# Four stages of a decoder on one core: block ends between stages against a shared memory map with work begun one stage early

### Which function is being tuned?

```python
x = _layernorm(x + _L0_attn_ref(x, w_qkv, w_out))                    # softmax attention, 16 heads of 128
x = _layernorm(x + _L0_xattn_ref(x, ctx, Wq, Wg, bg, Wkv, Wo))       # linear cross attention, 16 heads of 32, gated
x = _layernorm(x + _L0_ffn_ref(x, Wr, br, W1, W2))                   # 16 blocks of 128, the top 4 per token kept
x = _layernorm(x + _L1_attn_ref(x, Wq, Wk, Wv, Wo, gamma, beta))     # squared scores of normed heads, causal
x = _layernorm(x + _L1_xattn_ref(16, 128, 512, w, u, x, ctx))        # WKV recurrence over 128 positions
x = _layernorm(x + _L1_ffn_ref(x, W_g, W_u, W_d))                    # quantised rows, ternary weights, 2048 hidden
...
# in _L0_ffn_ref: every block is computed and then masked
prob = softmax(xf @ Wr.T + br); _, idx = top_k(prob, 4); mask = zeros.at[rows, idx].set(1.0)
h = gelu(einsum('nf,ibf->nib', xf, W1b), approximate=False) * mask[:, :, None]
y = einsum('nib,fib->nf', h, W2b)
# in _L1_attn_ref: q and k of each head go through a LayerNorm of (x * gamma + beta)
attn = where(tril, einsum('bqhd,bkhd->bhqk', q * D ** -0.5, k) ** 2, 0)
o = einsum('bhqk,bkhd->bqhd', attn, v) / (attn.sum(-1) + EPS)
```

### Which lines change?

One map of SBUF (25 units of 8,192 bytes a partition and a rest) holds the tiles of all stages, so that those of the following stage lie where the running one has none that are still used; the eight PSUM banks are one tensor. The identity is made once. Each stage is now five functions, one an engine, and a table `ahead` of pieces that the stage before it calls: the loads, high and low parts of the first weights and tokens, the first turns, in c the whole routing of its first group, and in d the folding of gamma into the weights. Stage a has a block; b, c and d share one, and a last short block clears semaphores. The last LayerNorm of b and its store run inside the first group of c. In d the decay tables are made during its first group. The loop over groups in c is unrolled in full, and the last two groups of a are written out apart. The diff, with changes of indentation alone left out (an unchanged line keeps its old indentation):

```diff
-def stage_memory(nc, ctx, held):
...
+UNIT = 8192
+UNITS = 25
+SPACE = UNITS * UNIT + 8000
 
 
-    used = []
+ACC_AT, STAGING_AT = (0, 4 * UNIT), 4 * UNIT
+B_KEYS_AT = (8 * UNIT, 10 * UNIT)
+B_SMALL_AT = (UNITS * UNIT, UNITS * UNIT + 1088)
+D_EARLY_AT, C_KEPT_AT = UNITS * UNIT + 4576, UNITS * UNIT + 5216
...
+class Memory:
 
-    return sb, sem, used
+
+    def __init__(self, nc, base):
+        self.nc, self.base, self.taken = nc, base, []
+
+    def free(self, at, size):
+        return at + size <= SPACE and all(at + size <= lo or hi <= at for lo, hi in self.taken)
+
+    def __call__(self, name, shape, dt=F32, at=None, start=0):
+        size = -(-math.prod(shape[1:]) * (2 if dt == BF16 else 4) // 32) * 32
+        if at is None:
+            at = min(place for place in [start] + [hi for lo, hi in self.taken if hi >= start] if self.free(place, size))
+        assert self.free(at, size), name
+        self.taken.append((at, at + size))
+        return self.over(name, shape, dt, at)
+
+    def over(self, name, shape, dt, at):
+        return self.nc.alloc_sbuf_tensor_at(name, shape, dt, offset=self.base + at)
...
+class Semaphores:
+
+
+    def __init__(self, nc):
+        self.nc, self.held, self.used = nc, ExitStack(), []
+
+    def __call__(self, name):
+        self.used.append(self.held.enter_context(self.nc.semaphore(name)))
+        return self.used[-1]
+
...
+        next_tokens(GROUPS - 1, TG - 1)
+        sp.wait_ge(w_split, GROUPS * 4 * KT)
+        cross.ahead["loads"](sp)
+        sp.wait_ge(xT_split, GROUPS * TG * KT)
+        cross.ahead["value_weights_load"](sp)
...
+                    if left == 1 and j == 1:
+                        cross.ahead["context_highs"](act)
+                    if left == 1 and j >= 2:
+                        cross.ahead["key_highs"](act, (2 * j - 4, 2 * j - 3))
...
+                if last:
+                    act.wait_ge(v_done, GROUPS * TG * TB + 1)
+                    cross.ahead["value_highs"](act)
...
+            if left == 1:
+                dve.wait_ge(added, ((GROUPS - 1) * TG + 2) * TB)
+                cross.ahead["statistics"](dve)
...
+                if left == 0 and j < HG - 1:
+                    cross.ahead["key_lows"](dve, (2 * j - 2, 2 * j - 1))
+            if left == 0:
+                cross.ahead["norm_in"](dve)
...
+    def value_weights_load(sp):
+        sp.dma_start(w_raw[V][:], w_dram[V]).then_inc(w_loaded[V], 16)
+
...
+    def lows(gps):
+        ln_in.power_step(gps, 0)
+        context_low(gps, 0)
+        for kt in range(KT):
+            gps.wait_ge(w_high, V * KT + kt + 1)
+            gps.tensor_tensor(w_l[V][:, kt], w_raw[V][:, kt], w_h[V][:, kt].bitcast(F32), ALU.subtract).then_inc(w_split, 1)
...
+    def last_statistics(dve):
+        dve.wait_ge(added, TG * TB + TB)
+        ln_out.statistics(dve, lambda i: acc[:, (TG - 1) * TB + i], TG - 1)
+
+    def last_power(gps):
+        ln_out.power_step(gps, TG - 1)
+
+    def last_rows(dve):
+        dve.wait_ge(ln_out.rstd_ready, TG)
+        for i in range(TB):
+            ln_out.apply(dve, acc[:, (TG - 1) * TB + i], acc[:, (TG - 1) * TB + i], i).then_inc(x1_ready, 1)
+
+    def last_store(sp):
+        sp.wait_ge(x1_ready, TG * TB)
+        sp.dma_start(x1_dram[TG - 1], acc[:, (TG - 1) * TB:TG * TB]).then_inc(x1_stored, 16)
+        sp.wait_ge(x1_stored, TG * 16)
+
+    def sync(sp, old, ffn):
+        for c in (Q, G, O):
...
+                ffn.ahead["weight_lows"](gps, range(4))
...
+                if not more:
+                    ffn.ahead["weight_lows"](gps, (4 + m,))
+                    if m == 1:
+                        ffn.ahead["scratch_free"](gps)
+            if more:
...
+                if not more:
+                    if i == 0:
+                        ffn.ahead["turned_highs"](act, (2, 3))
+                    if i == 2:
+                        ffn.ahead["logit_bias"](act)
+                    if i == 3:
+                        ffn.ahead["exps"](act)
                 if more:
...
+                if not more:
+                    if m == 0:
+                        ffn.ahead["store_mask"](act)
+                        ffn.ahead["weight_highs"](act, range(4))
+                    if m == 2:
+                        ffn.ahead["load_mask"](act)
+                    if m >= 2:
+                        ffn.ahead["weight_highs"](act, (2 * m, 2 * m + 1))
                 a_highs(KT - 1)
...
+                if not more:
+                    if i == 0:
+                        ffn.ahead["turned_lows"](dve)
+                    if i == 3:
+                        ffn.ahead["shift"](dve)
+                        ffn.ahead["choose"](dve)
                     if more and i == 2:
...
+                if not more:
+                    if i == 0:
+                        ffn.ahead["turns"](pe, (0, 1))
+                    if i == 2:
+                        ffn.ahead["logits"](pe)
+                    if i == 3:
+                        ffn.ahead["logits_back"](pe)
                     if i == 0:
...
-def groups(eng, body):
+def groups(body):
 
-    body(0, True, True)
-    with eng.Fori(1, TG - 1) as t:
-        body(t, False, True)
-    body(TG - 1, False, False)
+    for t in range(TG):
+        body(t, t == 0, t + 1 < TG)
 
...
+    def turned_lows(dve):
 
+        dve.wait_ge(cross.ahead["stored"], 32)
             dve.wait_ge(ident_ready, 2)
             dve.tensor_copy(identb[:], ident[:]).then_inc(identb_ready, 1)
             dve.wait_ge(wr_high, 1)
...
+                if first and i == 0:
+                    cross.ahead["last_statistics"](dve)
+                if first and i == 1:
+                    cross.ahead["last_rows"](dve)
...
+        for n in range(FIRST_PIECES, NC * 4):
+            if n == 16:
+                cross.ahead["last_store"](sp)
+            if n == 24:
+                sp.wait_ge(cross.ahead["stored"], TG * 16)
+            piece(sp, n)
...
+        sp.wait_ge(cleared, 1)
+        powered.ahead["loads"](sp)
+        store(TG - 1)
+        sp.wait_ge(x2_stored, TG * 16)
...
+    def loads(sp):
+        sp.wait_ge(ffn.ahead["xT_done"], TG * KT)
             sp.dma_start(xs[:], x2_dram[0]).then_inc(S["xs_loaded"], 16)
-            sp.dma_start(w_raw[0], w_dram[V]).then_inc(w_loaded[0], 16)
-            sp.dma_start(w_raw[1], w_dram[Q]).then_inc(w_loaded[1], 16)
             sp.dma_start(gamma[:], gamma_dram.rearrange("(a n) -> a n", a=1).broadcast_to([P, HD])).then_inc(S["small_loaded"], 16)
             sp.dma_start(beta_row[:], beta_dram.rearrange("(a n) -> a n", a=1).broadcast_to([P, HD])).then_inc(S["small_loaded"], 16)
             for j in range(4):
                 sp.dma_start(beta[j * HD:(j + 1) * HD], beta_dram.rearrange("(n a) -> n a", a=1)).then_inc(S["small_loaded"], 16)
-            sp.dma_start(wu[:], wu_dram).then_inc(S["small_loaded"], 16)
-            sp.dma_start(ramp[:], w_row_dram.rearrange("(a n) -> a n", a=1).broadcast_to([P, D])).then_inc(S["small_loaded"], 16)
-            for c in (K, O):
+
+        sp.wait_ge(ffn.ahead["h_done"], (TG - 1) * NB + 4)
+        for c in range(4):
+            if c >= K:
...
+    def w_highs(act, c, kts):
+
+        act.wait_ge(ffn.ahead["h_done"], (TG - 1) * NB + (6, 8, 10, 12)[c])
+        if c in (Q, K):
+            act.wait_ge(S["w_fold"], 2 + 4 * c)
+        else:
+            act.wait_ge(w_loaded[c], 16)
+        for kt in kts:
+            act.activation(w_h[c][:, kt], w_raw[c][:, kt], ACT.Copy).then_inc(S["w_high"], 1)
+
+    def scalar_ahead(act, i):
+        if i in TURN_AT:
+            xT_high(act, 0, TURN_AT.index(i))
+        if i in SPLIT_AT:
+            c, half = divmod(SPLIT_AT.index(i), 2)
+            w_highs(act, c, (2 * half, 2 * half + 1))
+
...
+    def vector_ahead(dve, i):
+        if i in TURN_AT:
+            xT_low(dve, 0, TURN_AT.index(i))
+        if i == 4:
+            head_mean_of_beta(dve)
+        for c in (Q, K):
+            if i in FOLD_AT[c]:
+                fold(dve, c, FOLD_AT[c].index(i))
+        if i in SPLIT_AT:
+            c, half = divmod(SPLIT_AT.index(i), 2)
+            w_lows(dve, c, (2 * half, 2 * half + 1))
...
+    def tensor_ahead(pe, i):
+        if i in TURN_AT:
+            turns(pe, 0, (TURN_AT.index(i),))
...
+        dve.wait_ge(ffn.ahead["stored"], TG * 16)
...
-    held = [ExitStack() for _ in range(4)]
-    with nc.sbuf_tensor("acc", [P, TG * TB, D], F32) as acc:
-        used = self_attention(nc, x_dram, xT_dram, w_attn_dram, acc, held[0])
-        used = linear_cross_attention(nc, ctxT_dram, w_cross_dram, bg_dram, acc, x1_dram, held[1], used)
-        held[0].close()
-    used = blockwise_ffn(nc, w_ffn_dram, wr_dram, br_dram, x1_dram, x2_dram, held[2], used)
-    held[1].close()
-    powered_wkv_ternary(nc, x2_dram, ctxT_dram, w_powered_dram, gamma_dram, beta_dram, wu_dram, w_row_dram, w_ternary_dram, x4_dram, out_dram, held[3], used)
-    held[2].close()
-    held[3].close()
...
+        with nc.Block() as block:
```

(222 more changed lines are left out.)

3569 lines of the change are left out of this document (1794 added, 1775 removed), and 10 rows, old and new, of the table slots.

### Where does the old version spend its time?

How to read it: one execution, slowest core, us unless ns; L and a number is a source line. 1 busy time by engine, 2 the same in 40 slices (tenths; PEclk the granted TensorE clock), 3 DMA queues, 4 the chain that set the end, 5 groups by cost and what they waited for, 6 DMA issues and landing times. The chain is left out here.

```text
span 2210.9 us, 29440 instructions
## 1 busy us (share of the span) xinstructions
PE 2059.4 (93%) x11179; PEld 1644.1 (74%) x11200; DVE 1073.2 (49%) x1815; ACT 849.0 (38%) x1706; POOL 428.3 (19%) x359
## 2 busy tenths in 40 slices
PE   8999999999999998799996899999959999899997
PEld 6888888888888887678875678888747777655664
DVE  2333333333333333677666533322255778989763
ACT  4333433343343333422221432222234554687443
POOL 3000300030012000212101122222212432344432
PEclk9999999999999999899998999999979999899999
DMA  4002000200110001210101422101031002260001
GB/s 190 19 19 95 19 21 29 102 19 19 44 70 19 19 19 45 89 39 1 38 19 58 145 94 86 53 24 67 10 147 50 23 18 82 110 214 35 20 20 38
DMA packets 25920, 123.12 MB, mean 56 GB/s; under 512 B 3632, under 2 KB 3696, under 8 KB 14576
## 3 DMA queue, kind: packets, MB, share of 16 engines
q1 hardware_dynamic: 23408, 113.59, 14.1%
q10 hardware_dynamic: 2432, 8.46, 1.2%
HBM read 107.29 MB, written 14.75 MB: 55 GB/s over the span
## 5 line engine op out<-in xcount | busy, mean ns | idle before, releaser
L59 PE MATMUL a_ring<-a_xT_h,a_w_h 128*128 128x512 f32 x512 | 208.5, 407 | 4.7 <-POOL a_w_l L155 3.0
L247 DVE COPY a_kT<-a_ring 128x512 f32<-128x512 f32 x64 | 44.3, 692 | 331.2 <-PE a_ring L61 315.1
L61 PE MATMUL a_ring<-a_xT_h,a_w_l 128*128 128x512 f32 x512 | 200.3, 391 | 0.0
L60 PE MATMUL a_ring<-a_xT_l,a_w_h 128*128 128x512 f32 x512 | 199.9, 390 | 0.0
L155 POOL TENSOR_TENSOR a_w_l<-a_w_raw,a_w_h 128x512 fp32r<-128x512 f32 x64 | 81.0, 1309 | 594.0 <-ACT a_w_h L161 593.9
L1088 DVE TENSOR_TENSOR c_act_m<-c_act_f,c_mask_rows 128x512 f32<-128x512 f32 x64 | 44.3, 692 | 223.2 <-ACT c_act_f L977 217.9
L920 POOL TENSOR_TENSOR c_act_l<-c_act_m,c_act_h 128x512 fp32r<-128x512 f32 x64 | 82.7, 1293 | 293.1 <-ACT c_act_h L979 293.1
L190 ACT ACTIVATE a_probs<-a_ps_s,a_negmax 128x128 f32<-128x128 f32 x256 | 90.7, 366 | 94.5 <-DVE a_negmax L254 94.5
L205 ACT ACTIVATE a_v<-a_ring 128x512 f32<-128x512 f32 x64 | 38.0, 598 | 219.1 <-PE a_ring L61 216.7
L1520 POOL TENSOR_TENSOR d_oT_l<-d_inv_o,d_oT_h 128x512 fp32r<-128x512 f32 x64 | 88.7, 1386 | 155.3 <-ACT d_oT_h L1666 155.1
L59 PEld LDWEIGHTS a_ring<-a_xT_h,a_w_h 128*128 128x128 f32 x512 | 96.4, 188 | 23.5 <-POOL a_w_l L155 6.8
(11 more groups left out here) (368 smaller groups left out, 5209.5 us busy)
## 6 DMA issues: line engine op xcount, KB each, us to landing
a_xT_raw<-in_xT_dram SPq DMA_DIRECT2D x16, 1024.0 KB, 4.9
a_w_raw<-in_w_attn_dram SPq DMA_DIRECT2D x12, 1024.0 KB, 9.9
f_raw<-in_w_ternary_dram SPq DMA_DIRECT2D x12, 1024.0 KB, 4.9
c_res<-in_w_ffn_dram SPq DMA_DIRECT2D x32, 256.0 KB, 3.2
c_mask_rows<-c_mask_dram ACTq DMA_DIRECT2D x16, 512.0 KB, 3.6
a_w_raw<-in_w_attn_dram SPq DMA_DIRECT2D x16, 256.0 KB, 6.1
acc<-in_x_dram SPq DMA_DIRECT2D x1, 4096.0 KB, 20.8
b_c_raw<-in_ctxT_dram SPq DMA_DIRECT2D x4, 1024.0 KB, 6.1
```

The source lines that it names most:

```text
L59: nc.tensor.matmul(out, st_h, mv_h, start=first, stop=False)
L60: nc.tensor.matmul(out, st_h, mv_l, start=False, stop=False)
L61: return nc.tensor.matmul(out, st_l, mv_h, start=False, stop=last)
L247: dve.tensor_copy(kT[:, j % 2], ring[2 * (j % 2) + 1][:]).then_inc(k_ready, 1)
```

### How long did it take before?

| what | value |
|---|---|
| time, median of 3 runs | 2217.53 us (2215.59 to 2218.33) |
| the profiled execution: its own time / its span | 2212.66 us / 2210.9 us |
| busy, of the span | PE 2059.4, PEld 1644.1, VectorE (DVE) 1073.2, ScalarE (ACT) 849.0, GpSimd (POOL) 428.3 us |
| mean granted TensorE clock | 0.971 |
| last matmul of stage a ends / first DMA of stage b is issued | 875.68 / 876.80 us |
| first matmul of b | 893.38 us |
| last matmul of b ends / first of c / first expert matmul of c | 1192.1 / 1210.34 / 1220.94 us |
| last matmul of c ends / first of d / first projection of d | 1598.8 / 1615.88 / 1624.22 us |
| busy from 893 to 1192 us (299 us, stage b) | PE 278.0, DVE 207.8, ACT 77.8, POOL 41.7 us |
| busy from 1210 to 1599 us (389 us, stage c) | PE 377.1, DVE 124.2, ACT 116.3, POOL 87.0 us |
| short waits of TensorE for c's first routing | 1.4 (turned rows), 0.9 (logits), 1.2 us (mask) |
| wait of TensorE for c_act_l in c | 7.9 us in two, the longest 7.2 |

### What did the forecast say?

TensorE was taken to bound the kernel, busy 2,059.4 of 2,210.9 us. Terms of 51 + 6 + 3 + 3 + 8 = 71 us, less 9 us for new waits, net about 62 us, gave 2,155 us, range 2,141 to 2,172.

### Faster or slower?

New time over old: 0.9757, so faster.

The changed kernel took 2164.19 us (median of 4 runs, 2158.28 to 2165.48), beside 2216.99 us for the kernel before (4 runs, 2215.59 to 2218.33): a ratio of 0.9757, 95% interval 0.9738 to 0.9776, or 52.8 us less. The forecast was 2,155 us with a range of 2,141 to 2,172.

What follows compares the result with a forecast made beforehand.

Steps and rivals of the forecast that it cites:

- That TensorE's idle time is what can be won: Whole kernel: matmuls stay, so gain comes only from TensorE's 151.5 us of idle time and from work at a low clock.
- That work done a stage early closes the first gap: Start of the cross attention: moving loads and splits into the attention's last token group removes a single wait of 17.7 us.
- That the same closes the second gap: Start of the FFN: moving loads and splits into the cross attention's last group removes a single wait of 18.2 us.
- That early routing gives 2 to 3 us: First FFN group: routing done early saves 2 to 3 us, from three short waits of 1.4, 0.9 and 1.2 us.
- 6 us for the last stage's weight splits: Last stage: its weight splits, 7.6 us in two waits, move under matmuls and give 6 us.
- 3 us for the FFN's first activation wait: FFN: its first activation wait gives perhaps 3 us.
- The block end, priced near 1 us: First stage boundary, the only one keeping a block end: the trace prices it near 1 us; 2 us were kept there.
- that all three gaps go, for 51 us: Three changes of stage: waits of 17.7, 18.2 and 17.1 us, 53.0 in all, go except 2 us, giving 51.
- New waits, taken as 9 us: Cross attention's last group and last stage: extra VectorE work, GpSimd splits and the x2 store give back 9 us.
- The clock, taken as 8 us: Slow windows behind the three restarts: less work at half clock gives 8 us.

### Why the prediction held, and which step of it missed

The main cause of the measured 52.8 us is that two of three serial stage starts are gone from TensorE's path: its wait at the start of the cross attention fell from 17.7 to 1.3 us and that at the start of the FFN from 18.2 us to none. Beside them, the last stage's weight splits, for which TensorE had waited 7.6 us, run under the FFN's matmuls.

- **That TensorE's idle time is what can be won.** Right. Its busy time was 2,059.4 us and then 2,052.8; its idle time fell from 151.5 to 109.6 us.
- **That work done a stage early closes the first gap.** Right. With the loads, constants, statistics and splits of the cross attention put back at its head, and the block end as in the changed kernel, a wait of 14.1 us came back and the kernel took 2177.3 us, 13.1 us more.
- **That the same closes the second gap.** The gap closed, but for another reason. With the routing and the first weight splits of the FFN put back at its head the kernel took 2167.35 us, only 3.2 us more, and TensorE turned the FFN's first rows 0.2 us behind the start of the cross attention's last product. What had held the 18.2 us was, by the trace of the kernel before, the last LayerNorm and its store (up to the next block's first issue, 11.5 us), and then the loads of the first group's rows and of the logits' weights and bias (another 6.7 us to the first turn). The change reads those rows in SBUF, loads the weights and bias early, and puts LayerNorm and store under the FFN's first products. The prediction named a store only for the third gap. No run puts LayerNorm and store back alone.
- **That early routing gives 2 to 3 us.** In keeping with the 3.2 us of that same run, which also moved the first weight splits and lies inside the interval of the changed kernel: the head became 14.1 us long, the cross attention 14.5 us shorter and the FFN 3.2 us longer.
- **Two smaller terms, 6 us for the last stage's weight splits and 3 us for the FFN's first activation wait.** Both were a little low. The splits' waits of 7.6 us are gone, and from the last stage's first projection to its first scores it takes 17.9 us and not 25.8. The FFN's waits for activations fell from 7.9 to 2.2 us.
- **The block end, priced near 1 us.** This step priced only the first boundary, which is the one that keeps its end, and the trace shows 1.3 us of wait there. The other two were dearer in the kernel before, where the next block's first issue came 11.5 and 11.3 us behind TensorE's last product. With all early work kept and the two other block ends put back the kernel took 2182.54 us, 18.4 us more; 1.0 us of wait stood behind the cross attention and 11.5 us behind the FFN, whose LayerNorm and store had to land first.
- **The step that failed: that all three gaps go, for 51 us.** The third didn't go in this form; it moved, so that 34.6 of the 53.0 us of waits went. The prediction took the third gap for a store and its reload. But the store is of the last group's rows and the load of x2's first, stored long before: only the order of the program tied them. In the changed kernel the load of x2's first rows still stood in SyncE's queue behind a store that waits for a LayerNorm, and TensorE waited the same 17.1 us for it inside the FFN's last group. With this one load issued 68 us sooner the kernel took 2147.32 us, 16.9 us less. Moving a load's consumer forward moved the wait with it, since the load itself hadn't moved past the store.
- **New waits, taken as 9 us.** Mis-sized. The misplaced load alone is 17.1 us. The attention stage was 5.5 us longer than in the one trace of the kernel before, which nothing in the sum foresaw; as that execution was 4.3 us shorter than the median, this may not be the change's. Around the routing the cross attention grew by 12.2 us, but most of that is work that the FFN's head no longer does.
- **The clock, taken as 8 us.** Mis-sized. By busy time times missing clock, in windows of 5 us, the low clock cost 28.4 us up to 2160 us before and 24.3 us up to 2150 us with the change: 4 us won. The wait in the FFN brought its own stretch of low clock (granted 0.50 and 0.68 in the window in which it ended and the next), which cost 3.0 of the 24.3 us. In the Trainium skill, "TensorE: Matmul & The Clock Gate", section "What's actually happening", the engine has two clocks, 1.2 GHz after idling and 2.4 GHz once busy; the trace agrees, with 0.50 granted from 1485 to 1500 us, behind the stop at 1480 us, and 1.00 there when the load came in time.

So the sum (62 us net) lay 9 us above the measured 52.8 us, and the time fell inside its range with one large term wrong. That is in part luck: the 9 us set aside for other waits stood in for half of the one that came. Without the misplaced load the same change would have given 2218.1 - 2147.3 = 70.8 us, close to the 71 us that the sum had before its deduction, though with other terms: more from the last stage's start and less from the clock.

The Trainium skill, "DMA: Bandwidth & Descriptors", section "Rules for kernel authors", advises to issue a transfer early, compute, and wait for its semaphore late. The traces agree: with the load issued at 1422 us for a turn at 1480 us TensorE didn't wait, and with the issue at 1490.5 us, behind the time of use, it waited 17.1 us.

### What carries over to other kernels?

When work is moved ahead of a stage's end, follow each of its inputs back through the queue that issues it: a load that stands behind a store with a wait comes as late as that wait, wherever its consumer was moved. To close a gap between two stages, first take out of the chain what needn't be there (a load of rows that are still in SBUF, a LayerNorm and its store that can run under the next products); work that TensorE has to do in either place won little by being moved here (3.2 us for a routing chain with a head of 14.1 us). The block ends of this kernel cost what the slowest engine still had to finish: 1.0 us behind the cross attention and 11.5 us behind the FFN. A trace shows this ahead of any change, as the time from TensorE's last product to the next block's first issue. And before one stage is compared in two traces, see how far each execution lies from its kernel's median: 5.5 us of a difference here hang on one trace that was 4.3 us off.

### What did the runs show of the hardware that I had not expected?

- The low clock in the last stage cost 11.0 us in the changed kernel, and 14.4 us with the row load early, where the FFN was 20 us shorter and the whole kernel 16.9 us. The last stage's program was the same. It isn't the price of the wait that went: in two kernels with this last stage that keep the wait, and have the cross attention's early work back at its head, it cost 14.3 and 13.9 us. What decides between the two sizes is open.
- The first weights and tokens landed later in every trace with the change than in the one trace of the kernel before, an execution 4.3 us shorter than its median. ScalarE began the last piece of the first weights at 12.5 to 13.2 us in seven traces and at 10.2 us in the one before, with the same transfers in the same order. With GpSimd's early constants taken away the piece was still begun at 13.2 us, and with the token tile at its old place too at 12.8 us, so neither is the reason. Whether the change is, a second trace of the kernel before would tell.
- A clock below full came without a long stop, too: in the changed kernel the windows from 1185 to 1195 us show 0.91 and 0.75, behind two waits of TensorE of 0.5 and 2.1 us.
